# A non-local block with pyramid pooling: split fp32r products replaced by plain fp32 matmuls

**Profiler page.** One profiled execution on the slowest core, in us unless ns is written; L12 is line 12 of the kernel. 1 busy time (PEld: TensorE's weight loads), 2 busy tenths in 40 slices (PEclk: granted clock), 3 DMA queues, 4 the chain that ended last, 5 costly groups with the idle time before them and its releaser, 6 DMA issues.

```text
span 383.0 us, 4570 instructions; the slowest of 8 cores (378.0 to 383.0 us)
## 1 busy us (share of the span) xinstructions
PE 321.2 (84%) x1488; PEld 281.2 (73%) x1488; DVE 342.7 (89%) x534; ACT 256.1 (67%) x409; POOL 199.2 (52%) x153
## 2 busy tenths in 40 slices
PE   1868689996899798997798789996898798786796
PEld 0457479865888588976798588875898597786675
DVE  1689998999999989999999999999999989979961
ACT  1328947297675858596775958577675958684744
POOL 1240547438492756736493666627493665905300
PEclk9989968999999998998999998999999989988999
DMA  7930000000550032400441033400520011100314
GB/s 189 321 130 2 2 0 0 2 0 3 171 164 9 1 118 96 130 0 0 173 137 37 1 116 98 130 0 0 174 86 2 1 77 51 44 0 0 131 43 171
DMA packets 10646, 26.90 MB, mean 70 GB/s; under 512 B 1536, under 2 KB 2688, under 8 KB 10624
## 3 DMA queue, kind: packets, MB, share of 16 engines
q1 hardware_dynamic: 9504, 26.22, 20.5%
q10 hardware_dynamic: 1120, 0.40, 0.5%
HBM read 13.51 MB, written 13.11 MB: 69 GB/s over the span
## 4 chain that ended last, share of the span: by engine, by line
DVE 58%; PE 26%; issue 7%; ACT 3%; DMA 3%; ACTq 1%; DVEq 0%
DVE half_max L1126 11%; DVE probs_lo L1250 9%; DVE gT_lo L1226 7%; DVE gT_hi L1218 5%; PE f_ps L629 4%; DMA Ww_sb<-in_W_wT 3%; DVE theta_lo L1100 3%; PE f_ps L631 3%; PE f_ps L630 3%; DVE derived_max L1150 3%; DVE probs L1123 3%; DVE pair_sums L1260 3%; ACT probs L918 3%; DVE probs L1131 2%; DVE probs_lo L1194 2%
## 5 line engine op out<-in xcount | busy, mean ns | idle before, releaser
L473 POOL TENSOR_TENSOR probs_lo<-probs,probs_hi 121x800 fp32r<-121x800 f32 x67 | 138.7, 2083 | 74.7 <-ACT probs_hi L945 74.5
L918 ACT ACTIVATE probs<-f_ps,neg_max 121x800 f32<-121x800 f32 x72 | 66.1, 925 | 63.0 <-DVE neg_max L1139 63.0
L945 ACT CAST probs_hi<-probs 121x800 fp32r<-121x800 f32 x86 | 70.9, 859 | 4.3 <-PE pair_b L661 4.1
L629 PE MATMUL f_ps<-theta_hi,phi_hi 128*121 128x400 f32 x144 | 54.6, 379 | 20.4 <-ACT probs L918 14.8
L659 PE MATMUL pair_b<-probs_hi,gT_hi 121*128 121x400 f32 x168 | 60.0, 357 | 3.8 <-DVE probs_lo L1250 2.1
L660 PE MATMUL pair_b<-probs_hi,gT_lo 121*128 121x400 f32 x168 | 59.2, 353 | 0.0
L1126 DVE TENSOR_REDUCE half_max<-f_ps 121x1 f32<-121x800 f32 x56 | 54.0, 984 | 5.8 <-PE f_ps L631 4.9
L661 PE MATMUL pair_b<-probs_lo,gT_hi 121*128 121x400 f32 x168 | 59.0, 351 | 0.0
L630 PE MATMUL f_ps<-theta_lo,phi_hi 128*121 128x400 f32 x144 | 52.8, 366 | 0.0
L631 PE MATMUL f_ps<-theta_hi,phi_lo 128*121 128x400 f32 x144 | 52.7, 366 | 0.0
L629 PEld LDWEIGHTS f_ps<-theta_hi,phi_hi 128*121 128x121 f32 x144 | 27.9, 194 | 28.1 <-ACT probs L918 19.6
(11 more groups left out here) (151 smaller groups left out, 655.8 us busy)
## 6 DMA issues: line engine op xcount, KB each, us to landing
x_ring<-in_x SPq DMA_DIRECT2D x32, 400.0 KB, 4.7
out<-x_ring SPq DMA_DIRECT2D x30, 400.0 KB, 2.5
out<-x_ring SPq DMA_DIRECT2D x4, 200.0 KB, 1.9
tw_sb<-in_theta_wT ACTq DMA_DIRECT2D x1, 128.0 KB, 6.4
y_sb<-in_g_wT ACTq DMA_DIRECT2D x1, 128.0 KB, 8.5
Ww_sb<-in_W_wT ACTq DMA_DIRECT2D x1, 128.0 KB, 12.8
gb_sb<-in_g_b ACTq DMA_DIRECT2D x1, 0.5 KB, 8.1
tb_sb<-in_theta_b ACTq DMA_DIRECT2D x1, 0.5 KB, 9.2
```

What stands on the lines that cost most here:

```text
L473: nc.gpsimd.tensor_tensor(slot(b, g, 1), group_of(b, g), slot(b, g, 0).bitcast(F32), ALU.subtract).then_inc(group_lo_ready, 1)
L629: nc.tensor.matmul(dst, hi, theta_hi[:, chunk(c)], start=True, stop=False)
L918: nc.scalar.activation(probs[0:SR, b % 2, t, chunk(2 * half, 2)].rearrange("p (c n) -> p c n", c=2), score_units(b, t)[half][0:SR, :, 0:CW ...
L945: nc.scalar.copy(slot(b, g, 0), group_of(b, g)).then_inc(group_hi_ready, 1)
```

**Old kernel.**

| what | value |
|---|---|
| time, median of 3 runs | 387.0 us (386.21 to 387.47) |
| span of the profiled execution, slowest core | 383.0 us (cores 378.0 to 383.0) |
| TensorE matmul busy | 321.2 us, 84%, 1488 records |
| TensorE weight load busy | 281.2 us, 73% |
| VectorE busy | 342.7 us, 89% |
| ScalarE busy | 256.1 us, 67% |
| GpSimd busy | 199.2 us, 52% |
| mean granted TensorE clock, this core | 0.951 |

**Computes.**

```
phi   = psp(g_w x + g_b)                    # [128, 725]
theta = theta_w x + theta_b                 # [128, 1600]
f     = softmax over positions (theta^T phi)
y     = softmax over positions (f phi^T)
z     = W_w y + W_b + x
out   = relu(batchnorm(z))
```

**Change tried.** Every split product becomes one fp32 matmul on the unsplit operands. The high and low parts, their buffers, their slots, their semaphores and the operations that wrote them are gone. phi gets two buffers (`phi_ring`), and TensorE reads it directly, so ScalarE writes the next phi once the scores of two batches earlier have been made. y is read from `y_sb` directly, so VectorE overwrites it only when the outputs of the batch before are made. The factor 1/4 of the pooling window moves from the weights of g into the activation that writes phi. The two biases get a semaphore of their own. The order of what stays is unchanged on every engine.

```diff
-        phi = sb("phi", [P, SP])
+        phi_ring = sb("phi_ring", [P, 2, SP])
-        phi_hi = sb("phi_hi", [P, 2, MADE * SR], F32R)
-        phi_lo = sb("phi_lo", [P, 2, MADE * SR], F32R)
-        theta_hi = sb("theta_hi", [P, N], F32R)
-        theta_lo = sb("theta_lo", [P, N], F32R)
+        theta = sb("theta", [P, N])
...
             def make_g(b):
-                    x_hi, x_lo = probs_hi[:, Q_SLOT, h, 0:FINE], probs_lo[:, Q_SLOT, h, 0:FINE]
-                    nc.tensor.matmul(dst, gw_hi[:, h, :], x_hi, start=(h == 0), stop=False)
-                    nc.tensor.matmul(dst, gw_lo[:, h, :], x_hi, start=False, stop=False)
-                    mm = nc.tensor.matmul(dst, gw_hi[:, h, :], x_lo, start=False, stop=(h == CH - 1))
+                    mm = nc.tensor.matmul(g_ps[:, 0, 0:FINE], gw_sb[:, h, :], quad_sums[:, h, :],
+                                          start=(h == 0), stop=(h == CH - 1))
...
             def scores(b, t):
-                    hi, lo = phi_hi[:, b % 2, tile(t)], phi_lo[:, b % 2, tile(t)]
-                    nc.tensor.matmul(dst, hi, theta_hi[:, chunk(c)], start=True, stop=False)
-                    nc.tensor.matmul(dst, hi, theta_lo[:, chunk(c)], start=False, stop=False)
-                    mm = nc.tensor.matmul(dst, lo, theta_hi[:, chunk(c)], start=False, stop=True)
+                    mm = nc.tensor.matmul(dst, phi_ring[:, b % 2, tile(t)], theta[:, chunk(c)], start=True, stop=True)
...
             def y_group(b, g):
                 if c == 0:
-                    pe.wait_ge(gT_parts_ready, GC * b + q + 1)
-
-                wait_hi(pe, b, g)
-                pe.wait_ge(group_lo_ready_dve if g in dve_groups(b) else group_lo_ready, lo_count(b, g))
+                    wait_probs(pe, b, q)
+                    pe.wait_ge(gT_scaled_ready, GC * b + q + 1)
...
-                    p_hi, p_lo = slot(b, g, 0)[:, i], slot(b, g, 1)[:, i]
-                    nc.tensor.matmul(dst, hi, p_hi, start=(t == 0), stop=False)
-                    nc.tensor.matmul(dst, lo, p_hi, start=False, stop=False)
-                    mm = nc.tensor.matmul(dst, hi, p_lo, start=False, stop=(t == ST - 1))
+                    mm = nc.tensor.matmul(dst, gT_scaled[0:SR, t * P:(t + 1) * P], probs[0:SR, b % 2, t, chunk(c)],
+                                          start=(t == 0), stop=(t == ST - 1))
...
             def make_out(b, k):
-                    pe.wait_ge(W_parts_ready, b + 1)
+                    pe.wait_ge(yexp_ready, b + 1)
+                    pe.wait_ge(W_scaled_ready, b + 1)
...
-                    nc.tensor.matmul(dst, hi, y_hi, start=(b < LAST), stop=False)
-                    nc.tensor.matmul(dst, lo, y_hi, start=False, stop=False)
-                    mm = nc.tensor.matmul(dst, hi, y_lo, start=False, stop=True)
+                    mm = nc.tensor.matmul(dst, Ww_scaled[:, h * P:(h + 1) * P], y_sb[:, chunk(2 * pair + c)],
+                                          start=(b < LAST), stop=True)
...
             def save_phi_fine(b):
-                    act.wait_ge(phi_lo_ready, b)
                     act.wait_ge(gT_ready, b)
+                phi = phi_ring[:, b % 2]
+                if b > 1:
+
+                    act.wait_ge(f_ready, 2 * MADE * (b - 1))
...
-                nc.scalar.copy(slot(b, g, 0), group_of(b, g)).then_inc(group_hi_ready, 1)
...
             def save_y(b, c):
                 if c == 0 and b > 0:
 
-                    dve.wait_ge(y_lo_ready, 2 * b)
+                    dve.wait_ge(o_ready, 4 * b)
...
-            def scale_gT_lo(b, lot):
...
-            def scale_gT_hi(b, lot):
+            def scale_gT(b, lot):
                 dve.wait_ge(gT_saved, b + 1)
                 dve.wait_ge(zinv_ready, GC * b + lot + 1)
+                if b > 0:
+
+                    dve.wait_ge(group_used, GROUPS * b)
...
-            def group_lo(b, g):
-
-                wait_hi(dve, b, g)
-                nc.vector.tensor_tensor(slot(b, g, 1), group_of(b, g), slot(b, g, 0).bitcast(F32),
-                                        ALU.subtract).then_inc(group_lo_ready_dve, 1)
```

More of the change, by code:

```diff
@@ L40, in psp_nonlocal_kernel @@
     GROUPS = NC * GC
[L41 to L45, removed]
     BY_CHUNKS = (0, 3)
     BANK = 512
-    assert CW <= BANK and N == NC * CW and ST == GC * GT and GROUPS % SLOTS == 0
+    assert CW <= BANK and N == NC * CW and ST == GC * GT
     level_at, at = {}, 0
@@ L82, in psp_nonlocal_kernel @@
         quad_sums = sb("quad_sums", [P, CH, FINE])
-        phi = sb("phi", [P, SP])
+        phi_ring = sb("phi_ring", [P, 2, SP])
         phi_sums, sums_8 = quad_sums[:, 0, 0:COARSE], quad_sums[:, 1, 0:PYRAMID[2]]
         mean_scale = sb("mean_scale", [P, COARSE])
-        phi_hi = sb("phi_hi", [P, 2, MADE * SR], F32R)
-        phi_lo = sb("phi_lo", [P, 2, MADE * SR], F32R)
-        theta_hi = sb("theta_hi", [P, N], F32R)
-        theta_lo = sb("theta_lo", [P, N], F32R)
+        theta = sb("theta", [P, N])
         gT = sb("gT", [P, 2, ST * P])
-        gT_hi = sb("gT_hi", [P, ST * P], F32R)
-        gT_lo = sb("gT_lo", [P, ST * P], F32R)
+        gT_scaled = sb("gT_scaled", [P, ST * P])
         probs = sb("probs", [P, 2, ST, N])
-        probs_hi = sb("probs_hi", [P, SLOTS, GT, CW], F32R)
-        probs_lo = sb("probs_lo", [P, SLOTS, GT, CW], F32R)
         neg_max = sb("neg_max", [P, ST])
@@ L191, in psp_nonlocal_kernel @@
         zinv_ready = sem("zinv_ready")
[L192 to L197, removed]
+        gT_scaled_ready = sem("gT_scaled_ready")
         group_used = sem("group_used")
@@ L202, in psp_nonlocal_kernel @@
         yzinv_ready = sem("yzinv_ready")
[L203 to L206, removed]
+        W_scaled_ready = sem("W_scaled_ready")
         o_ready = sem("o_ready")
@@ L237, in pair_sums_of_phi @@
                     (sums[:, REST:FINE // 2], phi[:, 0:SR], phi[:, SR:2 * SR]))
[L240 to L243, removed]
+        WEIGHT_DMAS = 2
+        BIAS_DMAS = 2
         LANDED = 2 * 16
@@ L292, in groups_through @@
             return GROUPS * b + (LAST_ORDER if b == LAST else IN_ORDER).index((c, GC - 1)) + 1
[L294 to L308, removed]
         def lot_tiles(lot):
@@ L318, in wait_probs @@
                 engine.wait_ge(derived_probs_ready, 2 * (b + 1))
[L320 to L348, removed]
         block = ctx.enter_context(nc.Block())
@@ L448, in coarse_phi @@
                 pool.wait_ge(phi_fine_ready, b + 1)
-                for dst, first, second in pair_sums_of_phi():
+                for dst, first, second in pair_sums_of_phi(b):
                     last = nc.gpsimd.tensor_tensor(dst, first, second, ALU.add)
@@ L458, in coarse_phi @@
                 pool.wait_ge(pool_step, SETUP_STEPS + HALVINGS * b)
-                nc.gpsimd.tensor_tensor(phi[:, COARSE_AT:SP], phi_sums, mean_scale[:],
+                nc.gpsimd.tensor_tensor(phi_ring[:, b % 2, COARSE_AT:SP], phi_sums, mean_scale[:],
                                         ALU.mult).then_inc(phi_ready, 1)
[L462 to L466, removed]
-            def group_lo(b, g):
[L469 to L474, removed]
             def end_of_first():
@@ L534, in _ @@
                 pair_lower(1, part)
[L536 to L539, removed]
             pool.wait_ge(x_landed[1][1], LANDED)
@@ L577, in transpose_phi @@
                     dst = gT_ps(b)[0:SR, t // TPB, (t % TPB) * P:(t % TPB + 1) * P]
-                    mm = nc.tensor.transpose(dst, phi[:, tile(t)], ident[:])
+                    mm = nc.tensor.transpose(dst, phi_ring[:, b % 2, tile(t)], ident[:])
                 mm.then_inc(gT_ready, 1)
@@ L592, in scores @@
             def scores(b, t):
-                if b < 2 and t == 0:
-                    pe.wait_ge(second_fine_lo_ready if b == 1 else first_fine_lo_ready, 1)
                 if t == (COARSE_AT // SR if b < 2 else 0):
-                    pe.wait_ge(phi_hi_ready, b + 1)
-                    pe.wait_ge(phi_lo_ready, b + 1)
+                    pe.wait_ge(phi_ready, b + 1)
+                elif b < 2 and t == 0:
+                    pe.wait_ge(phi_fine_ready, b + 1)
                 if t == 0:
@@ L648, in y_group @@
                 if c == 0:
-                    pe.wait_ge(gT_parts_ready, GC * b + q + 1)
-                wait_hi(pe, b, g)
-                pe.wait_ge(group_lo_ready_dve if g in dve_groups(b) else group_lo_ready, lo_count(b, g))
+                    wait_probs(pe, b, q)
+                    pe.wait_ge(gT_scaled_ready, GC * b + q + 1)
                 dst = y_chunk_ps(b, c)
-                for i in range(GT):
-                    t = GT * q + i
-                    hi, lo = gT_hi[0:SR, t * P:(t + 1) * P], gT_lo[0:SR, t * P:(t + 1) * P]
-                    p_hi, p_lo = slot(b, g, 0)[:, i], slot(b, g, 1)[:, i]
-                    nc.tensor.matmul(dst, hi, p_hi, start=(t == 0), stop=False)
-                    nc.tensor.matmul(dst, lo, p_hi, start=False, stop=False)
```

(171 more changed lines are left out.)

194 lines of the change are left out of this document (25 added, 169 removed).

**Forecast.** VectorE was taken as the bound (58% of the chain that ended last). Middle some 5 us, opening about 3, last batch 8 to 11, less a few us of clock: about 13 us off 387, so 374 us, 8 in 10 between 362 and 389.

**Effect.** The edit saved 5.7% of the run time.

The kernel takes 364.89 us (median of four executions; without the one named next, 363.56 to 365.26) against 387.19 us of the kernel before: a ratio of 0.943, 95% interval 0.939 to 0.946. One execution with two cores of a die at a clock of about 0.92 (390.6 us) is left out of the ratio. In a later set of runs the same kernel took 382.12 us against 386.05, a ratio of 0.989 (0.986 to 0.993).

The account below looks back on a forecast made before the run.

Parts of the forecast that it names:

- The main cause: VectorE loses about 150 of its 343 us and GpSimd 139 us of splitting, the waits that held TensorE.
- the prediction's count: TensorE, all batches: 54 products per batch, each dearer by 0.13 us, about 6.8 us per batch, 54 us in all.
- The price of a product: TensorE: a split product takes 0.55 us, a plain one 0.67 us, so a batch then needs 42.3 us.
- The sum for the middle: Middle batches: about 44 us apart before, 42.3 us of products and 1 us of waits after; gains some 5 us.
- The end: Last batch, where TensorE waited for gT_lo and slots: ends some 8 to 11 us earlier after fewer waits.
- The opening: Start of the kernel: drops the splitting of phi and of the weights, about 3 us.
- few us of lowered clock: Whole kernel: TensorE now pays a lowered clock directly, a few us taken off the gain.
- The warning of the other side: TensorE has no slack left: at clock 0.951 its 344 us become 362, about 396 us in all; slower given 0.16.

**Why the prediction was right, and where its terms were off.**

**The main cause: making the high and low parts, not the products, had set the time.** Predicted was that VectorE and GpSimd lose the splitting and that TensorE's waits go with it. Both sides were tried apart. With the splitting gone and three fp32r products kept, the kernel took 317.6 us, 68 us less than the 385.7 us of before on that chip. With the splitting kept and the products made plain fp32, it took 402.0 us, 16 us more. Both together gave 364.9 us against 387.2 us in the first set of runs. VectorE's busy time fell by 151 us, where about 150 were forecast. TensorE's listed waits fell from 58 us to 11 us. So the removal of the splitting brings the gain, and the plain form gives a good part of it back, as forecast: 54 us by the prediction's count, and 47 us between 317.6 and 364.9 us, which come from different sets of runs.

**The price of a product was right.** A split product was put at 0.55 us and a plain one at 0.67, from theta's rows of before, and a batch at 42.3 us of TensorE. The batches after follow exactly 42.32 us apart. The Trainium skill, page "FP8 and Floating Point Precision", section "TensorE Precision Notes", says that true fp32 makes four passes through the array. The trace agrees roughly: 0.67 us for one against 0.18 us for an fp32r matmul, 3.7 times.

**The sum for the middle came out, in part by luck.** A gain of some 5 us was forecast there, because 42.3 us of products and 1 us of waits per batch would replace a period of about 44 us; it was 4.8 us over five batches. But the period before was 43.28 us on average over these five, and the wait of 1 us did not come: TensorE waited for nothing after the opening. The two errors nearly cancel. The end was read rightly: 8 to 11 us forecast, 8.6 measured, where TensorE had waited 13 us in all before, half of it for gT_lo.

**Two terms were mis-sized, and in the first set the clock had the wrong sign.** The opening was put at about 3 us, for splitting phi and the weights. It brought 6.4 us: -0.9 up to the first theta, 1.4 in the first batch and 5.9 in the second. In the second batch TensorE had waited 2.99 us for theta_lo, and from 47 to 53 us its clock was granted at 0.51, the 1.2 GHz level. The prediction counted the operations that go and not the slow clock that follows the wait. And it took a "few us of lowered clock" off the sum as a price of the change. In the first set the clock was a part of the gain instead: before, its mean was 0.951, with stretches at 0.50 after pauses in the middle too (133 to 135 us, after 1.99 us without a matmul); after, all cores of the profiled run were at 0.995 or above. An estimate from these means and the spans: about 19 us lost to the clock before (0.049 of 383 us) and about 2 us after. How much of the gain came through the clock and how much through the waits themselves was not tried apart. The opening and the lowered clock make most of the distance from the 374 us that were predicted to the 364.9 us that were measured; the rest lies between the profiled spans (19.7 us apart) and the medians (22.3 us apart).

**The warning of the other side was half right.** It said that TensorE has no slack left and would pay for its clock directly, at 0.951 some 396 us. In a later set of runs it did pay: with the clock at 0.939 to 0.961 the same kernel took 382.1 us, 17 us more than in the first, and beat the kernel before by 1.1% instead of 5.7%. It came out 14 us below the warned time, which added 22 us of opening to a sum that already held the opening's products, and 8 us of waits that didn't come. The kernel before was nearly the same in all three sets, 387.2, 385.7 and 386.05 us. So the forecast of 374 us lies between two measured times of one kernel, 364.9 and 382.1 us, and which of them comes was not in its sum.

**What held TensorE before, by name.** With the splitting kept and plain products, TensorE's pause before the first output product of a batch ended 0.10 us after theta_lo on VectorE, which had stood behind two gT_lo operations of 2.86 us together, while the next two took 0.60 us. The kernel before has the same sequence. Its trace also shows what stretched gT_lo. First VectorE, then GpSimd, in one batch of the kernel before:

```profile
128.60 1.98 DVE L1226 SCALAR_TENSOR_TENSOR gT_lo<-gT,zinv,gT_hi 121x128 fp32r<-121x128 f32 x1
130.50 1.04 DVE L1100 SCALAR_TENSOR_TENSOR theta_lo<-pair_b,tb_sb,theta_hi 128x800 fp32r<-128x800 f32 x1
...
132.46 0.60 DVE L1226 SCALAR_TENSOR_TENSOR gT_lo<-gT,zinv,gT_hi 121x128 fp32r<-121x128 f32 x2
```

```profile
128.49 1.94 POOL L473 TENSOR_TENSOR probs_lo<-probs,probs_hi 121x800 fp32r<-121x800 f32 x1
130.39 1.30 POOL L465 TENSOR_TENSOR phi_lo<-phi,phi_hi 128x605 fp32r<-128x605 f32 x1
132.87 1.96 POOL L473 TENSOR_TENSOR probs_lo<-probs,probs_hi 121x800 fp32r<-121x800 f32 x1 [1.18 <-ACT probs_hi L945]
```

The gT_lo that started just after a subtraction on GpSimd ended 0.15 us after that subtraction, 1.98 us long; the two that started while GpSimd was idle took 0.30 us each. theta_lo, which reads one operand from PSUM, took 1.04 us with GpSimd at work beside it, as always in this kernel (1.037 to 1.050 us in all 16). The Trainium skill, page "SBUF — State Buffer", section "SBUF: two separate sides", says that VectorE with two SBUF inputs and GpSimd take an exclusive lock on a shared port pair. These durations agree with it. How busy GpSimd is does not say it all: VectorE's unchanged sum of x pairs (128x800) took 1768 ns on average before and 1350 ns with the splitting kept and plain products, with GpSimd busy about as long (199 and 197 us), and 989 ns after, with GpSimd busy 43 us. No run took away GpSimd's part alone, so its share of the gain is open.

**Reading phi directly from two buffers was not part of the gain.** With one buffer in place of two the kernel took 382.5 us against 382.1 us on the same chip. TensorE makes g of the next batch only behind the last scores, so the buffer is free when the next phi comes.

**What to carry to other kernels.**

When a product is split to save TensorE time, price the making of the parts on the other engines and the waits on it, not only the matmuls: here 0.13 us per product were saved, 54 us in all by the prediction's count, and about 150 us of busy time on VectorE and as much on GpSimd were paid, which cost the kernel 68 us. Undo the two halves of such a change one at a time: the net gain of 22 us in the first set is 68 us won and about two thirds of it given back. Look at the clock behind each pause as well as at the pause. And a kernel whose TensorE is busy without a gap has no slack for the clock: time it in more than one set of runs, and read the clock of each, before its gain is quoted.

**What the hardware showed that was not expected.**

With TensorE busy without a pause, each core's mean clock was granted at 0.995 to 1.000 in the profiled run of the first set (364.9 us). In a later set core 2 was granted 0.81 in stretches such as 170 to 184 us, once per batch, with 1.00 between them (382.1 us). On another chip, with one phi buffer, one die was at 0.970 to 0.974 and the other at 0.992 to 0.995. It is not peculiar to plain fp32: with three fp32r products on that chip, core 3 had such a stretch from 146 to 148 us. Whether the chip or its condition makes the difference is open: the chip of the first set isn't recorded, and even there one of four executions had two cores at 0.917 and 0.922 (390.6 us). The Trainium skill, page "TensorE: Matmul & The Clock Gate", section "Seeing it yourself", tells of a limiter that takes a die to 13/16 of the clock once three of its cores run dense matmuls, and holds it while the load lasts. The 0.81 agrees; that it holds does not: from 185 to 214 us TensorE was just as busy at 1.00, and in the profiled run of the first set the view of core 2 shows 1.00 in both such stretches that were read (79 to 94 and 124 to 139 us, with a DMA share of 0.38 and 0.40). Why the low stretches came in one part of the batch is open; in them the DMA share was higher (0.34 against 0.19) and VectorE's busy share lower (5.75 of 14 us against 16.98 of 29), and neither was varied.
